# Inverse deviations as exp(-0.5 ln(var + eps)), the tanh moved behind layer 0's first group, and two warm-up products fewer

**Profile.** The page is one execution under the profiler, slowest core; times in us unless marked ns, Lnnn a source line. Parts: engine busy times, 40 slices in busy tenths (PEclk is TensorE's granted clock), DMA queues, the critical chain, the costliest instruction groups (busy, mean ns, idle before and its releaser), DMA issues.

```text
span 222.3 us, 4232 instructions; the slowest of 8 cores (220.2 to 222.3 us)
## 1 busy us (share of the span) xinstructions
PE 208.2 (94%) x1623; PEld 169.5 (76%) x1623; DVE 129.9 (58%) x337; ACT 124.9 (56%) x277; POOL 30.8 (14%) x46
## 2 busy tenths in 40 slices
PE   7799899999999999999999999999999799999892
PEld 6797788879978978898996687567777557858491
DVE  0349986568669748314047829897881403255663
ACT  3357866727649955524454963067688543054943
POOL 3006910200000320075000005700000000000000
PEclk9999999999999999999999999999999999999997
DMA  5984999920000000012434432697000000000000
GB/s 94 271 255 117 377 338 318 271 85 0 0 3 0 0 0 3 0 46 37 70 62 67 70 60 45 212 310 242 3 0 4 3 0 0 4 0 0 0 3 18
DMA packets 9238, 18.82 MB, mean 85 GB/s; under 512 B 1946, under 2 KB 6530, under 8 KB 8706
## 3 DMA queue, kind: packets, MB, share of 16 engines
q1 hardware_dynamic: 9218, 18.55, 30.0%
HBM read 16.22 MB, written 0.10 MB: 73 GB/s over the span
## 4 chain that ended last, share of the span: by engine, by line
PE 70%; DVE 16%; ACT 5%; DMA 4%; issue 2%; SPq 0%; DVEq 0%; ACTq 0%
PE ps L536 11%; PE ps L511 7%; PE ps L520 7%; PE ps L442 6%; PE ps L790 5%; DVE negmin L1476 5%; PE ps L860 4%; DMA early<-in_wq 4%; PE ps L804 4%; DVE wide L1341 3%; PE ps L877 2%; PE ps L756 2%; PE ps L941 2%; PE ps L920 2%; PE ps L620 2%
## 5 line engine op out<-in xcount | busy, mean ns | idle before, releaser
L536 PE MATMUL ps<-pt,split 128*128 128x384 f32 (+5 forms) x144 | 36.0, 363 | 0.8 <-DVE pt L1362 0.8
L1074 ACT ACTIVATE pt<-ps 128x384 fp32r<-128x384 f32 (+5 forms) x48 | 23.6, 501 | 22.2 <-PE ps L520 22.2
L1362 DVE TENSOR_TENSOR pt<-ps,pt 128x384 fp32r<-128x384 f32 (+5 forms) x48 | 27.1, 569 | 11.8 <-ACT pt L1074 11.5
L511 PE MATMUL ps<-split,qr 128*128 128x512 f32 (+3 forms) x117 | 31.5, 398 | 0.3 <-DVE negmin L1341 0.3
L1181 ACT ACTIVATE wide<-ps 128x400 f32<-128x400 f32 (+1 forms) x48 | 20.8, 505 | 15.0 <-PE ps L790 15.0
L1341 DVE CUSTOM_DVE_ANT_0 wide<-ps,bias 128x512 f32<-128x512 f32 (+3 forms) x39 | 24.7, 654 | 5.3 <-PE ps L511 5.2
L536 PEld LDWEIGHTS ps<-pt,split 128*128 128x128 f32 (+1 forms) x144 | 24.0, 189 | 4.6 <-DVE pt L1362 2.4
L520 PE MATMUL ps<-ident,wide 128*128 128x128 f32 (+1 forms) x156 | 25.0, 273 | 0.6 <-ACT wide L1067 0.6
L1476 DVE TENSOR_REDUCE negmin<-ps 128x1 f32<-128x512 f32 (+1 forms) x39 | 23.2, 649 | 3.8 <-PE ps L756 3.3
L520 PEld LDWEIGHTS ps<-ident,wide 128*128 128x128 f32 (+1 forms) x156 | 19.3, 137 | 5.3 <-issue 1.4
L511 PEld LDWEIGHTS ps<-split,qr 128*128 128x128 f32 (+1 forms) x117 | 19.8, 185 | 3.1 <-issue 0.6
(11 more groups left out here) (236 smaller groups left out, 331.4 us busy)
## 6 DMA issues: line engine op xcount, KB each, us to landing
early<-in_gu SPq DMA_DIRECT2D x4, 688.0 KB, 9.0
early<-in_w SPq DMA_DIRECT2D x2, 1024.0 KB, 13.1
wqkv<-in_qkv SPq DMA_DIRECT2D x2, 768.0 KB, 16.3
split<-bias SPq DMA_DIRECT2D x32, 45.1 KB
early<-in_down SPq DMA_DIRECT2D x2, 640.0 KB, 11.1
early<-in_wq SPq DMA_DIRECT2D x1, 1024.0 KB, 8.6
early<-in_wo SPq DMA_DIRECT2D x1, 1024.0 KB, 9.9
wgate<-in_wgate SPq DMA_DIRECT2D x2, 512.0 KB, 11.1
```

Of the source, the lines that this page charges most:

```text
L511: last = pe.matmul(dst, w[:, col:col + m], v[:, k0:k1], start=i == 0, stop=i == 2)
L536: last = pe.matmul(ps[:, 6, 0:w], lh[0:kr, c, :], rh[0:kr, tt % RING, 0:w], start=c == 0 and i == 0, stop=c == CHUNKS - 1 and i == 2)
L1074: act.activation(pthi[0:kr, tt % RING, 0:w], ps[0:kr, 3 + tt % RING, 0:w], ACT.Copy).then_inc(a["pt_hi"], 1)
L1362: dve.tensor_tensor(ptlo[0:kr, tt % RING, 0:w], ps[0:kr, 3 + tt % RING, 0:w], pthi[0:kr, tt % RING, 0:w].bitcast(FP32), ALU.subtract).then ...
```

**Old kernel.**

| | before |
|---|---|
| time, median of 3 runs (lowest to highest) | 223.36 us (223.32 to 223.54) |
| the profiled execution's own time | 224.05 us |
| its span, slowest core (all cores) | 222.3 us (220.2 to 222.3) |
| mean granted TensorE clock of the cores | 0.992 to 0.999 |
| busy: PE, PEld, DVE, ACT, POOL | 94%, 76%, 58%, 56%, 14% |
| chain that ended last: PE, DVE, ACT, DMA | 70%, 16%, 5%, 4% |
| table loads of ScalarE | 16, 1283 ns each, 20.5 us |
| warm activations behind them | 16, 202 ns each |

**Computes.**

```python
# layer 0: gated cross-attention, 16 heads of 64
x = x + tanh(attn_gate) * (softmax(mask(q(layernorm(x)) @ k(ctx).T)) @ v(ctx)) @ Wo
x = x + tanh(ff_gate) * gelu(layernorm(x) @ W1) @ W2
# layer 1: causal self-attention, cross-attention, gated MLP; two experts chosen by token
x = x + dense(softmax(rope(q, k)) @ v)            # q, k, v from rms_norm(x)
x = x + cdense(softmax(cq(rms_norm(x)) @ ck.T) @ cv)
x = x + (silu(mi @ Wg) * (mi @ Wu)) @ Wd          # mi = rms_norm(x)
# layers 2 and 3: memory attention with a sigmoid gate
fused = x + sigmoid([x, m] @ W_gate + b) * m      # m = softmax(x @ mem.T / 16) @ mem
x = rms_norm(fused)                               # x * rsqrt(var + 1e-6) * w
```

**Modification.** ScalarE computes Ln(var + eps) and then Exp of -0.5 times that, in place, where it took the root and VectorE the reciprocal. Both functions are loaded as one set, `natural_log_exp_and_others`, with which the softmaxes' Exp runs too. Sets are now loaded by hand, without the spare activation: 11 loads for 16. The tanh of the two gates has a set of its own between two loops over the chunks in layer 0 (behind the last chunk of group 0; the set with Ln and Exp comes back ahead of group 1). The gates' load has its own semaphore, some semaphores are merged, and ahead of layer 1's cross-attention scores one warm-up product stands for three.

```diff
+LN_EXP, TANH, GELU, SILU, SIGMOID = ("natural_log_exp_and_others", "exp_and_others", "gelu_and_others",
+                                     "silu_and_others", "sigmoid_and_others")
...
@@ tensor engine
             pe.wait_ge(sa_made, 1)
-            pe.wait_ge(tok_std, 1)
+            pe.wait_ge(tok_ok, 1)
             causal_bias(0)
...
-            keep_warm(3, 3)
+            keep_warm(1, 3)
             cv_tile(2)
             for n in range(LAST1[0] + 1):
                 s1_piece(n)
...
@@ scalar engine
-            def table(func):
+            def table(name):
 
-                act.activation(warm[:, tables[0]:tables[0] + 1], eps5[:, 0:1], func)
-                tables[0] += 1
+                act.preload_act_table_set(name)
+
+            def inverse_root(dst, src, eps_col, done):
+
+                logs[0] += 1
+                act.activation(dst, src, ACT.Ln, bias=eps_col).then_inc(var_ln, 1)
+                act.wait_ge(var_ln, logs[0])
+                act.activation(dst, dst, ACT.Exp, scale=-0.5).then_inc(done, 1)
...
                 act.wait_ge(var_mm, n + 1)
                 if n < 4:
-                    act.activation(rstd[:, :], ps[:, VAR_BANK[n], 0:S], ACT.Sqrt, bias=(eps5 if centre else eps6)[:, 0:1])\
-                       .then_inc(std_ok, 1)
+                    inverse_root(rstd[:, :], ps[:, VAR_BANK[n], 0:S], (eps5 if centre else eps6)[:, 0:1], std_ok)
                 if token is not None:
-                    act.activation(rtok[0:S, token:token + 1], ps[0:S, VAR_BANK[n], P:P + 1], ACT.Sqrt,
-                                   bias=eps6[0:S, 0:1]).then_inc(tok_std, 1)
+                    inverse_root(rtok[0:S, token:token + 1], ps[0:S, VAR_BANK[n], P:P + 1], eps6[0:S, 0:1], tok_ok)
...
+            table(LN_EXP)
             act.wait_ge(consts, 1)
-            table(ACT.Sqrt)
-            norm(0, ACT.Exp, centre=True)
+            norm(0, None, centre=True)
...
-                    if k == 0 and s == RB0 + 2:
-                        act.wait_ge(load["wv0"], 32)
+                    if k == 0 and s == CHUNKS - 1:
+                        table(TANH)
+                        act.wait_ge(load["gates"], 16)
                         act.activation(tgate[:, :], tgate[:, :], ACT.Tanh).then_inc(gates_ok, 1)
+                    if k == 1 and s == 0:
+                        table(LN_EXP)
...
-            table(ACT.Sqrt)
             c0_out(3, 6, M0)
             norm(1, None, centre=True)
             cv_out(0)
-            table(ACT.Gelu)
+            table(GELU)
...
-            table(ACT.Sqrt)
-            norm(2, ACT.Exp, token=0)
+            table(LN_EXP)
+            norm(2, None, token=0)
...
-            table(ACT.Sqrt)
-            norm(3, ACT.Exp)
+            norm(3, None)
...
-            table(ACT.Sqrt)
-            norm(4, ACT.Silu, token=1)
+            norm(4, SILU, token=1)
...
-            table(ACT.Exp)
+            table(LN_EXP)
             for l in (2, 3):
-                if l == 3:
-                    table(ACT.Sqrt)
...
                 if l == 3:
-                    norm(5, ACT.Exp, token=2)
+                    norm(5, None, token=2)
...
-                table(ACT.Sigmoid)
+                table(SIGMOID)
...
+                table(LN_EXP)
-            table(ACT.Sqrt)
             norm(6, None, token=3)
...
@@ vector engine
             def norm(n, g, bvec=None, src=x, dst=xn):
                 dve.wait_ge(std_ok, n + 1)
-                chain(dve.reciprocal(rstd[:, :], rstd[:, :]))
...
-            def deviations(n):
-                dve.wait_ge(std_ok, n + 1)
-                chain(dve.reciprocal(rstd[:, :], rstd[:, :]))
-
-            def token_deviations(k):
-                dve.wait_ge(tok_std, k + 1)
-                dve.reciprocal(rtok[0:S, k:k + 1], rtok[0:S, k:k + 1]).then_inc(tok_ok, 1)
```

More of the change, by code:

```diff
@@ L122, in build_layers @@
         negbig = sb("negbig", [P, 1])
-        warm = sb("warm", [P, 16])
         tgate = sb("tgate", [P, 2])
@@ L238, in build_layers @@
         load = {n: sem(f"load_{n}") for n in [
-            "x", "consts", "pos", "ctxT", "wq", "wk0", "mask", "ctx", "wv0", "wo", "w12", "qkv", "rot", "d1", "l1att", "kst0", "kst1", "kst2", "kst3",
-            "mem", "gate", "gu", "down"]}
+            "x", "consts", "pos", "ctxT", "wq", "wk0", "gates", "mask", "ctx", "wv0", "wo", "w12", "qkv", "rot", "d1", "l1att", "kst0", "kst1", "kst2", "kst3",
+            "mem", "gu", "down"]}
         consts = sem("consts")
@@ L243, in build_layers @@
         std_ok, norm_step, norm_ok = sem("std_ok"), sem("norm_step"), sem("norm_ok")
-        tok_std, tok_ok, gfold = sem("tok_std"), sem("tok_ok"), sem("gfold")
+        var_ln, tok_ok, gfold = sem("var_ln"), sem("tok_ok"), sem("gfold")
         gates_ok, q0_odd, pos_ok, cossin_mm, cossin_ok, vm_ok = (
@@ L247, in build_layers @@
         DENSE = ["q0", "o0", "f1", "f2", "qk", "rt", "vt", "d1", "cq", "cd", "gu", "dn",
-                 "qm", "mc", "g2", "g3"]
+                 "qm", "mc", "gt"]
         mm = {n: sem(f"{n}_mm") for n in DENSE}
@@ L351, in _ @@
             ld(hmask4[:, :], ins["hmask4"], "pos")
-            ld(tgate[:, :], ins["gates"].partition_broadcast(P), "wv0")
+            ld(tgate[:, :], ins["gates"].partition_broadcast(P), "gates")
             ld(wv0, ins["wv0"], "wv0")
@@ L367, in _ @@
                 ld(wmemT[:, l, :], ins["wmemT"][l], "mem")
-                ld(wgate[:, l, :, :], ins["wgate"][l], "gate")
+                ld(wgate[:, l, :, :], ins["wgate"][l], "mem")
             sp.wait_ge(A0["t_mm"], len(UNITS0) * CHUNKS)
@@ L587, in _ @@
                     if k == len(UNITS0) - 1 and s == C0_STEP:
-                        pe.wait_ge(load["wv0"], 32)
+                        pe.wait_ge(load["wv0"], 16)
                         pe.wait_ge(a["o_ev"], k)
@@ L683, in sa_transposes @@
                 last.then_inc(sa_t, 1)
-            pe.wait_ge(load["mem"], 64)
-            pe.wait_ge(load["gate"], 32)
+            pe.wait_ge(load["mem"], 96)
             pe.wait_ge(cv_ok, 2)
@@ L973, in _ @@
                     pe.matmul(ps[:, 5 + 2 * m, 0:S], wgate[:, l - 2, 2, m * P:(m + 1) * P], oT, start=False, stop=True)\
-                      .then_inc(mm[f"g{l}"], 1)
+                      .then_inc(mm["gt"], 1)
                 for c in range(C):
@@ L982, in _ @@
         def _(act):
-            tables = [0]
-            def table(func):
-                act.activation(warm[:, tables[0]:tables[0] + 1], eps5[:, 0:1], func)
-                tables[0] += 1
+            logs = [0]
+            def table(name):
[5 more added lines that the diff above has]
+                act.activation(dst, dst, ACT.Exp, scale=-0.5).then_inc(done, 1)
             def norm(n, then, centre=False, token=None):
@@ L1222, in _ @@
                 for m in range(C):
-                    act.wait_ge(mm[f"g{l}"], m + 1)
+                    act.wait_ge(mm["gt"], C * (l - 2) + m + 1)
                     act.activation(gate[:, m, :], ps[:, 5 + 2 * m, 0:S], ACT.Sigmoid, bias=vcol(f"b{l}", m))\
-                       .then_inc(ev[f"g{l}"], 1)
-            table(ACT.Sqrt)
+                       .then_inc(ev["gt"], 1)
+                table(LN_EXP)
             norm(6, None, token=3)
@@ L1405, in _ @@
             operands("f2", "ln_in")
-            deviations(2)
-            token_deviations(0)
+            dve.wait_ge(std_ok, 3)
             dve.wait_ge(cossin_ok, 1)
@@ L1454, in _ @@
             residual("d1", 2)
-            deviations(3)
+            dve.wait_ge(std_ok, 4)
             b = A1
@@ L1544, in _ @@
             operands("cd", "ln_post")
-            token_deviations(1)
             dve.wait_ge(tok_ok, 2)
@@ L1562, in _ @@
                 a_ = AM[l]
-                if l == 3:
-                    token_deviations(2)
                 for j, (k0, k1) in enumerate(PIECES):
@@ L1607, in _ @@
                 for c in range(C):
-                    dve.wait_ge(ev[f"g{l}"], c + 1)
+                    dve.wait_ge(ev["gt"], C * (l - 2) + c + 1)
                     dve.wait_ge(mm["mc"], (l - 2) * C + c + 1)
@@ L1617, in _ @@
                 last.then_inc(squared, 1)
-            token_deviations(3)
             token_norm(6, "n3")
```

**After the run.** Run time stayed within half a per cent, down by 0.34%.

The changed kernel takes 222.79 us (median of 20 runs), the kernel before 223.55 us in the same number of runs beside it: ratio 0.9966, 95% interval 0.9957 to 0.9974, so about 0.76 us faster (0.58 to 0.96 us by the interval).

The account below looks back on a forecast made before the run. The prediction took chains of single small instructions between products, passing from ScalarE to VectorE to TensorE, as the bound. Its terms -0.48, -0.48 and +0.1 made -0.86 us, so 222.5 us, range 222.0 to 223.2.

Parts of the forecast that it names:

- The term for layer 0's norm: Layer 0's second norm, ahead of the first feed-forward product: reciprocal of 0.78 us gives way to Exp of about 0.3, -0.48 us.
- Ahead of cross-attention: Layer 1's norm ahead of cross-attention: the same reciprocal stands ahead of the first scores, so -0.48 us again.
- the reason given for the two warm-up products: Ahead of layer 1's cross-attention scores: two warm-up products fewer let TensorE reach them in time for the -0.48 us.
- The feared way to slower: 0.6 us at the group's boundary reaches TensorE; earlier cross-attention lacks its stacked keys and gains nothing: 223.9 us; slower 0.06.
- That the table loads count for nothing: Five of 16 loads of 1.28 us go, but each lies where ScalarE waits for another engine anyway: nothing counted.
- The norms of self-attention and of layer 3: Off the path: the rotation waits for the products, and layer 3's first norm hides behind its scores; no gain counted.
- The tanh: Behind layer 0's first group: 2.8 us against 2.16 us idle, first copy 0.6 us later, VectorE not delayed, nothing lost.
- The last norm: The last norm gives up a reciprocal of 0.16 us for an Exp of about 0.26 us: +0.1 us.

**Why the prediction was right, and where its steps missed.**

The forecast was -0.86 us, 222.5 us; the kernel became 0.76 us faster, 222.79 us. The direction, the place and the mechanism hold. Two terms of the sum were too large, one saving by 0.10 us and one cost by 0.06 us, a cost of 0.10 us was not seen, and the way in which the tanh costs nothing was told wrongly. That the sum came within 0.1 us is in part luck: +0.10 and -0.06 us missed in the two terms, and +0.10 and -0.06 us that nobody looked for, partly cancel.

**The main cause: VectorE's reciprocal came off the way to TensorE in two norms.** Before, ScalarE took the root, and VectorE spent 0.78 us on the reciprocal of 128x100 values. Now an Exp of 0.29 us on ScalarE does that, right behind the Ln that stands for the root. Between the first ScalarE instruction and VectorE's scaling 1.19 us became 0.70 us. Cut at the same products, the stretch with layer 0's second norm went from 8.29 to 7.91 us and the one with the norm ahead of cross-attention from 3.84 to 3.35 us, together -0.87 us. With one such reciprocal put back in each of the two places, and all else left, they grew by 0.70 and 0.81 us, and the kernel took 1.0016 times the old time (0.9996 to 1.0036): the gain was gone.

**The term for layer 0's norm was too large: -0.48 us forecast, -0.38 us measured.** The step that failed was to take TensorE as waiting for the norm alone. It had 16 small products for the mean between, which ended at 102.45 us, and the feed-forward began at 102.52 us. The idle time of TensorE ahead of the feed-forward in the kernel before, 0.45 us, was less than the forecast saving; it was the bound to read (0.07 us of it is left now).

**Ahead of cross-attention -0.48 us was forecast and -0.49 us measured,** and the reason given for the two warm-up products (products whose result nobody reads) holds: with two fewer, TensorE reaches the scores in time. In the kernel before, the warm-ups and the products of the context's values ended just when the query was ready. With three warm-ups in the changed kernel the stretch took 3.80 us, with one warm-up in the old kernel 3.85 us: neither part alone gives more than 0.04 us. The feared way to slower, that the stacked keys would not yet be there for the earlier scores, did not come true: the scores begin 0.06 us behind the query, 0.05 us before.

**That the table loads count for nothing was right.** With all 16 loads back in their old places the kernel still took 0.9959 times the old time (0.9936 to 0.9982), and both norms kept their gain. Of the 7.5 us less on ScalarE in the profile these loads are 6.4 us, and they buy nothing. The norms of self-attention and of layer 3, forecast to lie off the path, do: the stretches around them, 13.39 and 43.98 us, did not change.

**The tanh: nothing was lost, as forecast, but not in the way that was told.** The forecast put tanh and both loads in one wait of 2.16 us and the next group's first copy 0.6 us late. In the changed program the second load stands behind that first copy, so each load has a wait of its own: 0.65 us of the first is left, and of the second wait, 1.23 us, nothing; the second copy is 0.09 us late, and VectorE takes up its first low part (what the rounded copy of a context chunk leaves over) at the same 2.32 us after the group's first scores. The place does matter: with tanh and loads at the eleventh chunk, TensorE waited 2.39 us, the granted clock fell to 0.50 for some six microseconds on the slowest core, and the kernel took 1.0209 times the old time (1.0151 to 1.0266).

**The last norm cost 0.04 us, not 0.1 us.** An Exp of 100x1 takes 0.20 us, not the 0.26 us of the root it was sized by; the root reads PSUM and a bias column, the Exp neither.

**Not foreseen: +0.10 us in cross-attention.** The second of its last four exponentials begins 0.48 us behind the first in place of 0.40 us (1.77 us for the four in place of 1.68 us, none of them more than 0.01 us longer by itself), and the stretch took 38.80 us on the median core for 38.70 us. Two more loads of the same set, one ahead of cross-attention and one behind, brought it back to 38.71 us, so the set is not the cause. The rest stays open.

The terms as measured, -0.38, -0.49, +0.10, +0.04 and -0.06 us in layer 0's later groups, which nobody looked for and whose cause stays open, make -0.79 us; the whole in one stretch is -0.82 us and the runs say -0.76 us.

Of a table load the Trainium skill (ScalarE: Activation LUTs, section "What ACT_TABLE_LOAD costs") says that it takes about 1283 ns and that a drain of about 1380 ns comes on top, 2.66 us a switch. The load's own time agrees: 1.28 us in every row here. The drain does not show: a copy began at 43.83 us and took 0.60 us, the load began at 44.44 us, and the tanh began at 45.74 us, so the switch took 1.31 us from the end of one activation to the start of the next. The measurement decides.

**What to carry to other kernels.**

Count an instruction only where TensorE waits for it, and at most for as long as TensorE stands idle there: an Exp of 0.29 us in place of a reciprocal of 0.78 us was worth 0.49 us where TensorE waited for nothing else, 0.38 us where it had other work to finish, while 6.4 us of table loads on ScalarE were worth nothing. When a chain gets shorter, see what else ends at the same time, filler products included, and shorten that too. An inverse root by Ln and Exp with one table set puts the shorter Exp in the place of the reciprocal, 0.70 us to the scaling in place of 1.19 us; the number of steps stays the same. For a column of 100x1 there is nothing to save (Exp 0.20 us, reciprocal 0.16 us).

**What the runs showed of the hardware beyond what was expected.**

- A single wait of 2.39 us of TensorE, in a program that keeps it busy on both sides, was followed on the slowest core by about six microseconds at a granted clock of 0.50. Six more cores fell to 0.50 behind the same wait, for some three to seven microseconds; on core 0 it was followed by 1.00. With this late low part the kernel took 2.1% longer than the old one.
- VectorE's reciprocal of 128x100 takes 0.78 us, its scaling of the same shape by a column and a tile 0.56 us for two; ScalarE's Exp from SBUF takes 0.29 us.
- Two loads of the set that was already there, one ahead of cross-attention and one behind it, took 0.09 us off the last four exponentials of cross-attention: the second of them began 0.40 us behind the first in place of 0.48 us. Loading the set that was already there took the full 1283 ns, as each of that run's 13 loads did.
